# Attention over 4096 keys on 64x64 tiles of TensorE, and two of eight probability groups left as two duos

**Profiler page.** One profiled execution on the slowest core, in us unless ns is written; L12 is line 12 of the kernel. 1 busy time (PEld: TensorE's weight loads), 2 busy tenths in 40 slices (PEclk: granted clock), 3 DMA queues, 4 the chain that ended last, 5 costly groups with the idle time before them and its releaser, 6 DMA issues.

```text
span 978.2 us, 12808 instructions; the slowest of 8 cores (974.3 to 978.2 us)
## 1 busy us (share of the span) xinstructions
PE 886.3 (91%) x4908; PEld 419.7 (43%) x4916; DVE 683.0 (70%) x1088; ACT 496.7 (51%) x616; POOL 548.0 (56%) x330
## 2 busy tenths in 40 slices
PE   5999999798899889879989989989899899889897
PEld 2443465343334334324654436554333334333364
DVE  8689367878777777745677865678777777775543
ACT  6466522355455455445646663235455546445532
POOL 8523411589889888853211233119889888887500
PEclk9799999899999999999999999989999999999999
DMA  4000100000000000000000000000000000000001
GB/s 102 1 0 1 44 1 1 1 1 1 1 2 1 1 1 1 2 1 0 17 16 12 0 1 1 1 1 1 1 1 1 1 1 1 1 2 1 1 11 33
DMA packets 3196, 6.45 MB, mean 7 GB/s; under 512 B 1152, under 2 KB 1408, under 8 KB 3072
## 3 DMA queue, kind: packets, MB, share of 16 engines
q1 hardware_dynamic: 2912, 5.60, 2.6%
q10 hardware_dynamic: 224, 0.04, 0.0%
HBM read 3.54 MB, written 2.10 MB: 6 GB/s over the span
## 4 chain that ended last, share of the span: by engine, by line
PE 64%; DVE 28%; ACT 3%; issue 3%; POOL 1%; DMA 0%; another core or an unknown queue 0%; ACTq 0%
PE acc L539 30%; PE work L539 20%; PE ring L539 13%; DVE mx L1301 10%; DVE mx L1346 3%; DVE pc L1391 2%; DVE keys L1594 2%; DVE mx_cols L1316 1%; ACT coarse L1004 1%; ACT probs L1078 1%; DVE y_pad L1408 1%; DVE c_pad L1412 1%; DVE inv L1364 1%; DVE upper_lower L1374 1%; PE acc L847 1%
## 5 line engine op out<-in xcount | busy, mean ns | idle before, releaser
L1078 ACT ACTIVATE probs<-work 128x1024 f32<-128x1024 f32 x320 | 316.2, 1022 | 273.6 <-PE work L539 254.9
L1301 DVE TENSOR_REDUCE mx<-ring 128x1 f32<-128x512 f32 x414 | 272.8, 687 | 106.3 <-PE ring L539 100.6
L481 POOL TENSOR_TENSOR duos<-probs 128x1024 f32<-128x1024 f32 x120 | 282.6, 2355 | 79.6 <-ACT probs L1078 51.9
L539 PE MATMUL acc<-probs,pt_ct 128*64 128x512 f32 x1024 | 260.8, 598 | 3.7 <-ACT probs L1078 2.1
L539 PE MATMUL ring<-keys,qall 128*64 128x512 bf16 (+1 forms) x756 | 168.0, 390 | 14.3 <-DVE mx L1301 7.2
L488 POOL TENSOR_TENSOR quads<-duos 128x512 f32<-128x512 f32 x120 | 158.2, 1318 | 37.4 <-PE acc L539 29.0
L539 PE MATMUL work<-qall,keys 128*64 128x512 bf16 x1024 | 160.9, 387 | 0.0
L539 PEld LDWEIGHTS acc<-probs,pt_ct 128*64 128x64 f32 x1024 | 76.1, 137 | 80.1 <-issue 52.3
L539 PEld LDWEIGHTS ring<-keys,qall 128*64 128x64 bf16 (+1 forms) x764 | 54.1, 109 | 117.0 <-DVE mx L1301 66.5
L539 PEld LDWEIGHTS work<-qall,keys 128*64 128x64 bf16 x1024 | 69.1, 112 | 70.8 <-issue 40.4
L539 PE MATMUL work<-y_pad,w 128*128 128x512 f32 x288 | 89.1, 449 | 2.2 <-DVE y_pad L1399 2.2
(11 more groups left out here) (146 smaller groups left out, 912.0 us busy)
## 6 DMA issues: line engine op xcount, KB each, us to landing
out<-quads SPq DMA_DIRECT2D x16, 128.0 KB, 2.4
x_in<-in_x SPq DMA_DIRECT2D x4, 256.0 KB, 5.2
x_in<-in_x SPq DMA_DIRECT2D x1, 1024.0 KB, 8.7
pc<-in_w_c SPq DMA_DIRECT2D x1, 576.0 KB, 6.0
pc<-in_w_c2p SPq DMA_DIRECT2D x1, 288.0 KB, 6.3
pc<-in_w_c2c SPq DMA_DIRECT2D x1, 288.0 KB, 7.3
idn<-in_ident SPq DMA_DIRECT2D x1, 64.0 KB, 5.8
wi<-in_w_in ACTq DMA_DIRECT2D x1, 32.0 KB, 4.1
```

Of the source, the lines that this page charges most:

```text
L481: nc.gpsimd.tensor_tensor(duos[:, :, :], probs[:, slot:slot + 2, :], probs[:, slot + 2:slot + 4, :], ALU.add).then_inc(duo_ready, 1)
L539: return nc.tensor.matmul(o, a, r, start=start, stop=stop)
L1078: nc.scalar.activation(probs[:, s % 8:s % 8 + 2, :], work[:, s % 4:s % 4 + 2, :], ACT.Exp).then_inc(exp_done, 1)
L1301: v.tensor_reduce(mx[:, par, lt, kc:kc + 1], ring[:, bank, :] if isinstance(bank, int) else bank, AX.X, ALU.max).then_inc(max_done, 1)
```

**Old kernel.**

| what | before |
|---|---|
| median of three runs | 980.03 us |
| profiled execution, its own time | 980.04 us |
| its span on the slowest core | 978.2 us |
| spans of the cores | 974.3 to 978.2 us |
| TensorE matmul busy | 886.3 us (91%) |
| VectorE busy | 683.0 us (70%) |
| GpSimd busy | 548.0 us (56%) |
| ScalarE busy | 496.7 us (51%) |
| busy in 246 to 406 us (large attention, first image) | TensorE 92%, VectorE 76%, GpSimd 84% |
| chain that ended last, by engine | TensorE 64%, VectorE 28% |

**Task.**

```python
# layer 0: attention over 1024 pooled keys, theta/phi of 8 channels, g of 32 channels
o = einsum('bct,bst->bcs', g, softmax(einsum('bcs,bct->bst', theta, phi)));  x = gamma * (w_o @ o) + x
# layer 1
p = bn_relu(conv3x3(x, w_pam1));  c = bn_relu(conv3x3(x, w_cam1))
q, k, v = wq @ p + bq, wk @ p + bk, wv @ p + bv        # 8, 8 and 64 channels, L = 4096 positions
p = gamma * einsum('ncm,nlm->ncl', v, softmax(einsum('nlo,nom->nlm', q, k), axis=-1)) + p
c = gamma_ca * (softmax(max(E) - E) @ c) + c,   E = c @ c.T      # 64 x 64
out = w_out @ (bn_relu(conv3x3(p, w_pam2)) + bn_relu(conv3x3(c, w_cam2))) + b_out
```

**Modification.**

- Keys and queries are kept in 64 partitions instead of 128: the split parts fit seven copies of eight channels and one block of eight rows for the maximum. Even chunks of keys lie in partitions 0 to 63 and odd ones in 64 to 127, and the queries lie in both halves (GpSimd writes them twice, ScalarE the maximum row twice). The queries move to the second half of `x_in`, so the next image is loaded in four parts.
- Scores and max units contract over 64 rows on 64x64 tiles; a pair takes one tile from an even chunk and one from an odd one.
- Weighing contracts 64 rows at a time into two PSUM banks, four matmuls for a pair where there were two.
- The second bank was the third bank of the units; units, sums, and the mix now share two banks. The maximum row goes through a score bank.
- Groups 3 and 7 of eight are added by GpSimd once and left as two duos; TensorE sums ten slots with ones instead of eight. ScalarE waits for the first addition of a group instead of the second.
- The tokens of a step, and the order of the units of the first step, are new.

```diff
-PE_STEP1 = ("u0 s0 u1 p u0 s1 u1 s2 u0 u1 s3 w0 u0 u1 S w1 u0 s4 T u1 s5 u0 w2 A u1 u0 w3 u2 s6 s7 u1 u0 u2 w4 w5 "
-             "u1 s8 u0 s9 u2 w6 u0 s10 u1 u2 s11 w7 u0 m1 u2 w8 w9 u0 u2 s12 u1 s13 u0 w10 w11 u1 s14 u0 u2 s15 "
-             "w12 w13 r1 w14")
-ACT_STEP1 = "r e0 k e1 e2 e3 e4 e5 e6 e7 e8 e9 e10 e11 y e12 e13 e14 e15"
-DVE_STEP1 = "u u u u k u u u u u n0 u n1 u n2 u u c n3 u u u u u u u u u u u u y u u u u u u u f"
+PE_STEP1 = ("u0 u1 s0 p s1 s2 w0 u0 u1 s3 w1 u1 S0 u1 s4 w2 u1 T u1 s5 w3 A0 u0 u1 s6 w4 u0 u1 s7 w5 u0 u1 s8 w6 "
+             "u0 u1 s9 w7 m1 u0 u0 s10 w8 u0 u0 s11 w9 u1 u0 u1 s12 w10 u0 u1 u0 s13 w11 u1 u0 u1 s14 w12 u0 u1 u0 "
+             "s15 w13 r w14")
+ACT_STEP1 = "r e0 k e1 e2 e3 e4 e5 e6 e7 e8 e9 y e10 e11 e12 e13 e14 e15"
+DVE_STEP1 = "u u k u u u u u n0 u n1 c u n2 u u n3 u u u u u u u y u u u u u u u u u u u u u u f"
...
-        keys1 = sb("keys1", [P, L], BF16)
+        keys1 = sb("keys1", [P, L // 2], BF16)
-        q1 = qall[:, L // 2:L].bitcast(BF16)
+        q1 = x_in[:, L // 2:L].bitcast(BF16)
-        quads = sb("quads", [P, GROUPS, CHUNK])
+        quads = sb("quads", [P, SLOTS, CHUNK])
...
# GpSimd, one group
-                pool.wait_ge(quad_ready, at + 2)
-                nc.gpsimd.tensor_tensor(duos[:, :, :], probs[:, slot:slot + 2, :], probs[:, slot + 2:slot + 4, :],
-                                        ALU.add).then_inc(duo_ready, 1)
+                if g in DUO_GROUPS:
+                    nc.gpsimd.tensor_tensor(quads[:, SLOT[g]:SLOT[g] + 2, :], *halves, ALU.add).then_inc(duo_ready, 1)
+                    return
+                if quads_done:
+                    pool.wait_ge(quad_ready, quads_done)
+                nc.gpsimd.tensor_tensor(duos[:, :, :], *halves, ALU.add).then_inc(duo_ready, 1)
...
# TensorE, a max unit, a score pair, a weighing pair, the sums
-                halves(bank, q1[:, c * CHUNK + lt * P:c * CHUNK + (lt + 1) * P],
-                       keys1[:, kc * CHUNK:(kc + 1) * CHUNK]).then_inc(smax_ready, 1)
+                halves(bank, query_tile(c, lt, kc), key_block(kc)).then_inc(smax_ready, 1)
-                        last = halves(work[:, t % 4, :], keys1[:, t * P:(t + 1) * P], q1[:, chunk(c)])
+                        h, own = C * (t % 2), pair_tiles(q)[t % 2] % QT
+                        last = halves(work[:, t % 4, :], key_block(pair_tiles(q)[t % 2] // QT)[:, own * P:(own + 1) * P],
+                                      q1[h:h + C, chunk(c)])
-                    w, bank = (gt[:, t, :], par) if layer == 0 else (pt_ct[:, t, 0:C], 0)
-                    last = mm(acc[h:h + C, bank, :], w, probs[:, t % 8, :], start=(q == 0),
-                              stop=(q == PAIRS[layer] - 1))
+                    else:
+                        for h in (0, 1):
+                            r = slice(C * h, C * h + C)
+                            last = mm(acc[o:o + C, h, :], pt_ct[r, pair_tiles(q)[t % 2], 0:C], probs[r, t % 8, :],
+                                      start=first, stop=final)
-                for g in range(GROUPS):
+                for g in range(SLOTS):
                     j = 32 * (g % 4)
-                    last = mm(acc[j:j + 32, 1, :], ones[:, :], quads[:, g, :], start=(g < 4), stop=(g >= 4))
+                    last = mm(sum_bank(c)[j:j + 32, :], ones[:, :], quads[:, g, :], start=(g < 4), stop=(g >= SLOTS - 4))
...
# ScalarE, before the exponential of a pair
-                        act.wait_ge(quad_ready, quad_no(b, c, g) + 1)
+                        act.wait_ge(duo_ready, group_no(b, c, g) + 1)
...
# GpSimd, the query parts
-                nc.gpsimd.tensor_tensor(q1[C:P, chunk(c)], rest[C:P, c % 2, :], second[C:P, c % 2, :],
-                                        ALU.subtract).then_inc(queries_split, 1)
+                for h in (0, C):
+                    last = nc.gpsimd.tensor_tensor(q1[h:h + C, chunk(c)], rest[C:P, c % 2, :], second[C:P, c % 2, :],
+                                                   ALU.subtract)
+                last.then_inc(queries_split, 1)
```

More of the change, by code:

```diff
@@ L52 @@
 QK_TAP = 1
-UNIT_TAPS = (9, 12, 15)
+UNIT_TAPS = (6, 11, 15)
 GROUPS = TILES[1] // GROUP
+DUO_GROUPS = (3, 7)
+SLOT = [g + sum(d < g for d in DUO_GROUPS) for g in range(GROUPS)]
+SLOTS = GROUPS + len(DUO_GROUPS)
 PAIRS = (TILES[0] // 2, TILES[1] // 2)
@@ L58 @@
 STEPS = 2 * NCH
-POOL_QUADS = (NCH - 1) * GROUPS + GROUPS // 2
+POOL_GROUPS = (NCH - 1) * GROUPS + GROUPS // 2
+QUADS = GROUPS - len(DUO_GROUPS)
+EVEN_QUADS = sum(g not in DUO_GROUPS for g in range(0, GROUPS, 2))
+POOL_QUADS = (NCH - 1) * QUADS + EVEN_QUADS
+DVE_QUADS = QUADS - EVEN_QUADS
 AHEAD = 5
@@ L109, with plan_ring1 @@
 RINGS0 = [plan_ring0(b) for b in range(B)]
-PE_STEP1 = ("u0 s0 u1 p u0 s1 u1 s2 u0 u1 s3 w0 u0 u1 S w1 u0 s4 T u1 s5 u0 w2 A u1 u0 w3 u2 s6 s7 u1 u0 u2 w4 w5 "
-             "u1 s8 u0 s9 u2 w6 u0 s10 u1 u2 s11 w7 u0 m1 u2 w8 w9 u0 u2 s12 u1 s13 u0 w10 w11 u1 s14 u0 u2 s15 "
-             "w12 w13 r1 w14")
-ACT_STEP1 = "r e0 k e1 e2 e3 e4 e5 e6 e7 e8 e9 e10 e11 y e12 e13 e14 e15"
-DVE_STEP1 = "u u u u k u u u u u n0 u n1 u n2 u u c n3 u u u u u u u u u u u u y u u u u u u u f"
-PE_LAST1 = ("s0 p s1 s2 w0 w1 s3 s4 w2 S w3 s5 T w4 s6 s7 w5 w6 s8 m1 s9 w7 s10 w8 w9 s11 w10 s12 w11 s13 w12 s14 "
-             "s15 w13 w14")
+PE_STEP1 = ("u0 u1 s0 p s1 s2 w0 u0 u1 s3 w1 u1 S0 u1 s4 w2 u1 T u1 s5 w3 A0 u0 u1 s6 w4 u0 u1 s7 w5 u0 u1 s8 w6 "
[3 more added lines that the diff above has]
+DVE_STEP1 = "u u k u u u u u n0 u n1 c u n2 u u n3 u u u u u u u y u u u u u u u u u u u u u u f"
+PE_LAST1 = ("s0 p s1 s2 w0 s3 w1 S0 s4 w2 T s5 w3 s6 w4 s7 w5 s8 m1 w6 s9 w7 s10 w8 s11 w9 s12 w10 s13 w11 s14 "
+             "s15 w12 w13 w14")
 ACT_LAST1 = "r e0 k e1 e2 e3 e4 e5 e6 e7 e8 e9 y e10 e11 e12 e13 e14 e15"
 DVE_LAST1 = "k n0 q1 n1 n2 q3 n3 y q5 q7"
-def plan_ring1():
-    had, plan, n = {0: None, 1: None, 2: None}, {}, 0
+def plan_ring1(first):
+    had, plan, n = {0: None, 1: None}, {}, 0
     for token in PE_STEP1.split():
-        if token[0] in "umr":
-            user = {"u": n, "m": "mix", "r": "row"}[token[0]]
+        user = {"u": n, "m": "mix", "S": None if first else "sum", "A": "attn" if first else None}.get(token[0])
+        if user is not None:
             bank = int(token[1])
@@ L136, in plan_ring1 @@
     return plan
-RING1 = plan_ring1()
+RINGS1 = [plan_ring1(first) for first in (False, True)]
+FIRST_VISITS = {2: (((0, 0), (1, 0)), ((2, 0), (3, 0)))}
+FIRST_VISITS.update({c: (((0, c - 2), (2, c - 3)), ((1, c - 2), (3, c - 3))) for c in range(4, NCH)})
+FIRST_VISITS[3] = (((0, 1), (1, 1)),)
+FIRST_VISITS[4] = (((0, 2), (2, 1)), ((1, 2), (3, 1)))
+FIRST_VISITS[NCH - 1] += (((2, NCH - 3), (3, NCH - 3)),)
+FIRST_LATE = tuple((lt, kc) for kc in (NCH - 2, NCH - 1) for lt in range(QT))
+FIRST_ORDER = tuple(u for c in range(2, NCH) for visit in FIRST_VISITS[c] for u in visit) + FIRST_LATE
 CAM_EXP = 2
-CAM_UNITS = (0, 1, 2, 3, 7, 8)
+CAM_UNITS = (0, 1, 2, 3, 5, 6)
 (BN1_G, BN1_B, BN1_M, BN1_V, BN2_G, BN2_B, BN2_M, BN2_V, B_QK, B_V, B_OUT, GAMMA0, GAMMA_PA, GAMMA_CA,
@@ L146 @@
 NCOL = 17
-LEVELS_K, LEVELS_Q = (0, 1, 0, 1, 2, 0, 2, 1), (0, 0, 1, 1, 0, 2, 1, 2)
+LEVELS_K, LEVELS_Q = (0, 0, 1, 0, 1, 2, 0, 2), (0, 0, 0, 1, 1, 0, 2, 1)
 MX_COL = 64
 X_PARTS = 4
-PROJ_LOADS = 8
+PROJ_LOADS = 9
 SETUP_STEPS = 11
@@ L325, in pair_no, with group_no @@
             return b * PAIRS_ALL + c * PAIRS[layer] + (layer * NCH * PAIRS[0] + q)
+        def group_no(b, c, g):
+            return b * POOL_GROUPS + c * GROUPS + (g if c < NCH - 1 else (g + 1) // 2)
         def quad_no(b, c, g):
-            return b * POOL_QUADS + c * GROUPS + (g if c < NCH - 1 else (g + 1) // 2)
+            some = range(0, g, 1 if c < NCH - 1 else 2)
+            return b * POOL_QUADS + c * QUADS + sum(i not in DUO_GROUPS for i in some)
         def step_no(b, layer, c):
@@ L353, in mix_bank, with sum_bank, ring_bank, key_block @@
         def mix_bank(c):
-            return ring[:, 1, :] if c == NCH else ring_bank("mix")
+            return ring[:, 1, :] if c == NCH else ring_bank(c, "mix")
+        def sum_bank(c):
+            return ring[:, 1, :] if c == NCH - 1 else ring_bank(c + 1, "sum")
         def in0_bank(b, c):
             return work[:, c % 4, :] if b == 0 else acc[:, c % 2, :]
-        def ring_bank(user):
-            bank = RING1[user][0]
-            return ring[:, bank, :] if bank < 2 else acc[:, 1, :]
+        def ring_bank(c, user):
+            return ring[:, RINGS1[c == 0][user][0], :]
+        def key_block(kc):
+            h = C * (kc % 2)
+            return keys1[h:h + C, chunk(kc // 2)]
+        def pair_tiles(q):
+            i, j = q % QT, q // QT
+            return 2 * j * QT + i, (2 * j + 1) * QT + i
         def bank0(bank, c):
@@ L409, in _ @@
                     sp.wait_ge(y0_ready, duet_no(b, NCH // 2))
-                    sp.dma_start(x_in[0:C, :], x[b + 1]).then_inc(x_loaded, 16)
+                    for i in range(X_PARTS):
```

(139 more changed lines are left out.)

83 lines of the change are left out of this document (43 added, 40 removed).

**Effect.** Run time went up by 7.6%.

The changed kernel is slower: 1,054.8 and 1,055.1 us in its undisturbed runs against 980.4 us before, a ratio of 1.0757 (95% interval 1.0731 to 1.0783).

What follows compares the result with a forecast made beforehand. The prediction took TensorE, GpSimd and VectorE, at 26 to 28 us and waiting for each other, to bound a step. Fourteen steps save 62 us, two 1 us each, 3 to 4 return: 980 less 60, 920 us, range 900 to 943.

Steps and rivals of the forecast that it cites:

- Scores and units get cheaper, weighing stays: Attention step, TensorE: 16 score pairs fall from 6.9 to 3.5 us, 32 units likewise; a weighing pair stays at 0.86 us.
- The strongest way to the other side: Sixteen attention steps: row halves not side by side, weighing adds 13.8 us each, about 1,200 us; chance of slower 0.06.
- the two banks: Units on two PSUM banks instead of three: if these bind, a step is 32 us and the kernel 942 us.
- VectorE waits more with two banks: Attention step: VectorE keeps 26.5 us but waits more on TensorE; step about 30.3 us, 32 if banks bind, from 34.7.
- TensorE needs 26 us a step: Attention step: TensorE's busy time falls from about 31.9 to about 26 us, longer sums and doubled max row included.
- GpSimd's two saved additions: Attention step: GpSimd loses two of eight second additions of 1.32 us, leaving 26.6 us busy, some 28 with gaps.

**Why the prediction was wrong.**

The kernel took 1,055 us where 920 were forecast with a range of 900 to 943, and went the other way.

**Main cause.** The change took the third PSUM bank from the units whose maxima VectorE reduces, and put the units in bundles of two or three ahead of each score and weighing pair. TensorE works off one queue in order, so it stands at a unit until VectorE has freed a bank, and then VectorE stands idle until TensorE has done the score and the weighing pair that come next. Put on the kernel before, on its old 128x64 tiles and with all quads, the new token strings alone, which hold both, took 1,071 us: 91 us lost, more than the 75 us of the whole change. The old order with its units on two banks took 1,027 us, so the bank costs 47 us and the new order 44 us on top. VectorE's waits for a unit grew with them: 107 us in the kernel before, 155 with the old order on two banks, 195 with the new order on two banks, 187 in the changed kernel. The new order with the units on three banks took 1,037 us, but most of those 57 us is another price, which the changed kernel does not pay: TensorE waited 2.80 us in a step for the maximum row, and its granted clock was 0.50 for some 3 us behind that.

**The account.** 980 us; +91 for order and two banks (1,071); -28 for the 64x64 tiles with all that belongs to them, the sums in the units' banks among it (1,043, measured as the changed kernel with all quads); +12 for the two groups left as duos (1,055).

**Step by step.**

- *Scores and units get cheaper, weighing stays.* Right. A unit, a score pair and a weighing pair together hold TensorE 1.12 us for 1.53, the score pair 0.24 us for 0.43, the weighing pair 0.86 us for 0.86. The Trainium skill, TensorEngine Tiling (Array Packing), section Key Properties, says that different tiles load weights and multiply in parallel; the trace agrees, with a unit and the score pair behind it starting 0.02 us apart.
- *The strongest way to the other side: the row halves do not run side by side, 1,200 us.* It did not happen. The way that did happen was named, as the two banks, but sized at 942 us at worst.
- *VectorE waits more with two banks, three engines at 26 to 28 us make a step of 30.3 us, 32 us if the banks bind.* This is the step that failed. An attention step of 512 queries took 39.8 us for 34.7 before, with TensorE 76%, VectorE 64% and GpSimd 67% busy. The forecast took the busy times and a margin; what binds is a loop through two engines, and its length has to be added up: one maximum 0.69 us, hand-over 0.05, score and weighing pair with the unit 1.12, unit to VectorE 0.49, in all 2.35 us for three units, while VectorE's own work is 1.89. Where the sums or the mix stand between two units, the turn is longer still: VectorE waits 2.34 to 2.36 us. The lines for this were to be had before: the token strings show which work stands between two units, and the rows gave the durations. The forecast used the durations for busy times alone, and gave the new order no term.
- *TensorE needs 26 us a step.* Neither shown nor refuted, as the busy share in the trace (76% of 39.8 us, 30 us) counts the tails of lone matmuls; it no longer decided anything.
- *GpSimd's two saved additions.* They were taken for relief of an engine near its limit. GpSimd was never the limit: with all quads back the kernel gains 12 us, for TensorE's sums of ten slots lie on the path and cost 0.85 us more a step.

The Trainium skill, TensorEngine Tiling (Array Packing), says in PSUM Bottleneck that tiling speeds up TensorE but not the evacuation of PSUM, and in Gotcha 1 that row tiling adds PSUM pressure. The runs agree: the weighing took the second `acc` bank for its second row half. With the weighing on 128 rows again the changed kernel took 1,108 us with two banks for the units and 1,064 us with the freed bank as a third, 44 us less.

**Open.** An order made for two banks on 64x64 tiles was not tried, nor what the 28 us would be without the second query copy, the doubled row and the sums in the units' banks. The new order was not taken apart either: what the bundles of units cost, and what the other moves in the strings, is argued from the timelines and not shown by a run of its own.

**What to carry to other kernels.**

Where two engines pass buffers to each other and one of them works through a fixed queue, add up the loop (buffer freed, whatever stands next in the queue, latency, consumer) and compare it with the consumer's own pace, before any busy share. A PSUM bank that a packing takes from such a ring can cost more (47 us here, in the old order) than the packing gives (28 us). Work moved from an engine that has slack onto one that is on the path, as two slots more to sum, is a loss however small (12 us here).

**What the runs showed of the hardware.**

- **A change of tile height costs time.** With scores and units on 64 rows and the weighing on 128, the first weighing matmul started 0.54 us after the first score instead of 0.24, and the next unit 1.01 us after it instead of 0.86: 0.45 us a pair, and 53 us in the kernel (1,108 against 1,055 us). With all of them on 128 rows, in the kernel before, a score pair took 0.43 us and a weighing pair the same 0.86 us.
- **A tiny VectorE operation can wait for GpSimd.** A subtraction over 4 columns took 0.18 us in the changed kernel, where GpSimd was idle. With the new order on the old tiles and three banks it began 0.28 us after a GpSimd addition, took 2.09 us and ended 0.03 us after it (330.38 and 330.35 us). In the kernel before it began later in such an addition, took 0.31 us and again ended 0.03 us after it. The Trainium skill, SBUF — State Buffer, section Who interferes with whom, has it that a VectorE instruction with two SBUF inputs contends with a GpSimd instruction that reads SBUF; the ends of the two agree with it.
- **Behind a wait of 2.80 us the clock was lower.** With the new order on the old tiles and three banks TensorE waited 2.80 us for the maximum row; after it the granted clock averaged 0.66 over 5 us, at 0.50 (1.2 GHz) from 332 to 335 us and 1.00 (2.4 GHz) before and after. The waits of the changed kernel, of up to 1.8 us, left it at 1.00 from 246 to 406 us.
